# New weights for a planner's order of work, and the maxima's transpose padded to 128 columns

## The chip, the cores and the metric

The kernel runs on the 8 cores of one Trainium2 chip as one program, each core with its share of the work. What is measured is device time in microseconds (us) of the slowest core, the lower the better.

## What is computed

Two transformer-like blocks with residuals over x of 2 batches x 1024 tokens x 128 features:

```
x = x + attn0(layernorm(x)) + lora_ffn(layernorm(x))   # attn0: 4 layers, 16 heads of 8,
                                                       # relative positions, causal, FF 512
x = x + attn1(layernorm(x)) + moe(layernorm(x))        # attn1: 16 heads of 64, causal
                                                       # moe: 8 experts, top 2, and a shared one
```

In each of the 4 layers of attn0: `scores = (q k^T + rel_shift((q+u) r^T)) * 8**-0.5`, a causal mask, softmax, times v, the output projection, then layernorm, gelu and two dense matmuls of 512.

## The kernel before

Four cores work on one batch; every core computes the 4 layers of attn0 for the whole batch and its own share of attn1 and the experts. The 1024 tokens are 4 chunks (c) of 256. A layer and chunk together are k = 0 to 15. A unit u is a layer, a chunk and a group of 4 heads; there are 64. The work is cut into named steps, and every engine walks through the same list of steps, PLAN, and carries out its part of each; the list thus sets each engine's order and that of the DMA queue on SyncE (SP).

The steps of a chunk ahead of attention: N1 (layernorm on VectorE), L1 (transposes on TensorE), Q and KV (projections), S1T, S1, S1R, S2, S2R (q, k and the position terms are split into three bf16 parts; S1 and S2 are copies on ScalarE), SW (the three parts are stored to DRAM by SP, one SW for each part), SR (three loads of the stacks `qst` and `kst` from there), POSR (four loads of position rows). IN, ROT and DENSE are input loads. Of a unit: A (first pass of scores, L1075, L1079, with the mask's matmul L1084; VectorE reduces each to maxima, L1460), MS (the two halves of the maxima are merged, and GpSimd splits them into two bf16 parts `mxs`, L834 and L837), M (TensorE transposes them, L1091), M2 (VectorE copies them to `nm`, L1477, and SP stores 2 rows into `qst`), B (second pass of scores with the maxima subtracted, L1106, L1112; ScalarE's exponential, L908), PV (probabilities times values, L1132, 9 columns of output a head, placed 32 columns apart), E and T (the context is copied out and transposed back, L1141). Behind the last unit of a chunk: X, O, N2, L2, F1 (L1163), F2 (L1173). After the last layer a second plan is made for attn1 and the experts (S, EX, TP, CV, XA, XT, UP, DN, Y).

PLAN comes from a small list scheduler, in_order (L140 on). It keeps a model time for each engine, and of all steps whose inputs are placed it takes the one with the smallest key: the earliest model start, less what HEAD_START and BY_CHUNK say for the kind of step, rounded to TICK = 0.051 us; between equal keys the smaller URGENCY decides. TILED says which kinds of step use TensorE in another tiling (PV, S, CV), and a change costs the model RETILE = 0.1 us. M is not among them.

The maxima's parts lie in a buffer of 16 columns a unit, and M reads these 16 as the stationary operand:

```python
mxs = sb("mxs", [P, ABUF, 2, GH * TPC], BF16)
pe.transpose(b.bitcast(BF16)[0:2 * GH * TPC, 0:P], mxs[:, u % ABUF].rearrange("p x m -> p (x m)"), ...
```

Of the kernel before, what the change touches and what calls it, by code (L numbers as in the profile page):

```python
# [18 lines left out]
BF16 = mybir.dt.bfloat16  # L19
ALU = mybir.AluOpType  # L20
# [3 lines left out]
P = 128  # L24
CORES = 8
NB, S, D = 2, 1024, 128
# [80 lines left out]


TICK = 0.051
URGENCY = {'A': 1.42, 'B': 1.89, 'PV': 2.79, 'T': 2.87, 'E': 0.46, 'M': 4.1, 'M2': 1.07, 'S': 0.56, 'EX': 2.51, 'TP': 2.42, 'CV': 2.7, 'XA': 2.13, 'XT': 2.64, 'UP': 2.24, 'DN': 0.39, 'ROUTE': 1.58, 'WT': 1.97, 'Y': 0.82}  # L110
FIRST = 0.461
FIRST_STEPS = ("N1", "L1", "Q", "KV", "S1T", "S1", "S1R", "S2", "S2R", "SW", "SR")
HEAD_START = {'T': 0.49, 'X': 0.47, 'O': 0.08, 'N2': 0.71, 'L2': 0.37, 'F1': 0.57, 'F2': 0.17, 'N1': 0.42, 'L1': 1.06, 'KV': 0.09, 'M': 0.18, 'E': 0.49, 'S': -0.36, 'EX': 0.21, 'CV': -0.06, 'XA': 0.31, 'XT': -0.3, 'UP': 0.35, 'DN': 0.04, 'ROUTE': -1.11, 'WT': -0.11, 'Y': -0.85}


BY_CHUNK = {'A': [0, 0, 0, 0], 'B': [0.01, 0, 0, 0], 'PV': [-0.21, 0, 0, 0.09], 'M': [0, 0, 0, 0], 'T': [0, 0, 0, 0], 'Q': [-0.0, 0.21, 0.39, 0], 'N1': [0, 0, 0.21, 0], 'F1': [0, 0.01, 0, 0], 'O': [0, 0.09, 0, 0]}
STACK_IN = 4.0
ROW_IN = 1.92
HOLD = 0.2
# [4 lines left out]
def chunk_of(name):  # L124

    return name[1] // NG % NC if name[0] in ("A", "B", "PV", "M", "T") else name[1] % NC
# [6 lines left out]
def in_order(todo, size):  # L133

    placed, free, held, order = {}, {}, {ring: [] for ring in size}, []
    after, tiling = {}, [0]

    def first_start(name):  # L140
        _, parts, deps, ring = todo[name]
        t = max([placed[d] + delay for d, delay in deps], default=0.0)
        t = max(t, free.get(parts[0][0], 0.0))
        if ring and parts[0][0] == "PE" and len(held[ring]) >= size[ring]:
            t = max(t, held[ring][-size[ring]])
        if parts[0][0] == "PE" and TILED.get(name[0], 0) != tiling[0]:
            t += RETILE
        return t

    names = {}  # L150
    for name, (_, _, deps, _) in todo.items():
        missing = {d for d, _ in deps}
        names[name] = len(missing)
        for d in missing:
            after.setdefault(d, []).append(name)
    can = [n for n, m in names.items() if not m]
    def key(name, t):

        if name[0] in BY_CHUNK:
            t -= BY_CHUNK[name[0]][chunk_of(name)]  # L160
        t -= HEAD_START.get(name[0], 0.0) + (FIRST if name[1:2] == (0,) and name[0] in FIRST_STEPS else 0.0)
        return round(t / TICK), URGENCY.get(name[0], todo[name][0]), t

    open_m, banked = {}, 0
    while can:

        blocked = open_m and banked - min(open_m.values()) >= NBANK
        name = min((n for n in can if not (blocked and todo[n][3] == "bank")), key=lambda n: key(n, first_start(n)))
        _, parts, _, ring = todo[name]
        t = first_start(name)  # L170
        for i, (engine, time) in enumerate(parts):
            t = max(t, free.get(engine, 0.0))
            if i and engine == "PE" and TILED.get(name[0], 0) != tiling[0]:
                t += RETILE
            if engine == "PE":
                tiling[0] = TILED.get(name[0], 0)
            if ring and engine == "PE" and len(held[ring]) >= size[ring]:
                t = max(t, held[ring][-size[ring]])
            t = free[engine] = t + time
            t += HOLD  # L180
            if ring and i and parts[i - 1][0] == "PE":
                held[ring].append(t)
        if ring and parts[-1][0] == "PE":
            held[ring].append(t + ENDED)
        placed[name] = t
        order.append(name)
        if name[0] == "M":
            open_m[name[1]] = banked
        if name[0] == "M2":
            del open_m[name[1]]  # L190
        banked += ring == "bank"
        can.remove(name)
        for n in after.get(name, ()):
            names[n] -= 1
            if not names[n]:
                can.append(n)
    assert len(order) == len(todo)
    return order
# [204 lines left out]
def build(nc, x_d, wall_d, vc_d, vb_d, wt_d, fb_d, ld_d, da_d, lu_d, ua_d, rot_d, pos_d,  # L403
# [3 lines left out]
    with ExitStack() as ctx:  # L407
        def sb(name, shape, dt=F32):
            return ctx.enter_context(nc.sbuf_tensor(name, shape, dt))
# [40 lines left out]
        rstd = sb("rstd", [P, NT])  # L450
        mxa = sb("mxa", [P, ABUF, GH, TPC])
        mxb = sb("mxb", [P, ABUF, GH, TPC])
        mxs = sb("mxs", [P, ABUF, 2, GH * TPC], BF16)
        nm = sb("nm", [2 * GH * TPC, ABUF, P], BF16)
        rz = sb("rz", [P, ABUF, TPC, GH])
        min1 = sb("min1", [P, 2, NU1])
# [54 lines left out]
        def s(name):  # L511
            if name not in names:
                names[name] = ctx.enter_context(nc.semaphore(name))
            return names[name]
# [4 lines left out]
        def fresh(eng, name, value):  # L519

            old = known.get((id(eng), name), 0)
            known[id(eng), name] = max(old, value)
            return value > old
# [260 lines left out]
        def _(pool):  # L784
# [4 lines left out]
            if fresh(pool, "pool_zero", 3):  # L789
# [7 lines left out]
            pool.memset(vst[:, :, :, :, HD0:HD0 + 1].rearrange("p u t h o -> p (u t h) o"), 1.0)\  # L797
                .then_inc(s("ones_set"), 1)
            pool.memset(wtp[:, :, 3 * KFULL:], 0.0).then_inc(s("ones_set"), 1)
            if fresh(pool, "half_set", 1):  # L800
                pool.wait_ge(s("half_set"), 1)

# [18 lines left out]
            for step in PLAN:  # L821
                kind = step[0]
                if kind == "MS":
                    u = step[1]
                    n = MSTEP[step]
                    if u in COMBINED:
                        if fresh(pool, "max_ready", COMBINED[u] + 1):
                            pool.wait_ge(s("max_ready"), COMBINED[u] + 1)
                    else:
                        all_emptied(pool, [("A", u, i) for i in range(len(a_items(UNITS[u][1])))])  # L830
                    if u >= ABUF:
                        filled(pool, ("M", u - ABUF))
                    mx = mxa[:, u % ABUF].rearrange("p h i -> p (h i)")
                    pool.tensor_scalar(mxs[:, u % ABUF, 0], mx, 1.0, None, ALU.mult).then_inc(s("max_parts"), 1)  # L834
                    if fresh(pool, "max_parts", 2 * n + 1):
                        pool.wait_ge(s("max_parts"), 2 * n + 1)
                    pool.tensor_tensor(mxs[:, u % ABUF, 1], mx, mxs[:, u % ABUF, 0], ALU.subtract)\  # L837
                        .then_inc(s("max_parts"), 1)
                if kind in ("SX", "AX"):
                    ln_rstd(step, step[1], 1e-5 if kind == "SX" else 1e-6)  # L840
                if kind in ("O", "F2"):
                    ln_rstd(step, step[1], 1e-6 if kind == "O" or step[1] < NK - NC else 1e-5)
                if kind == "NB1":
                    l, c = divmod(step[1], NC)
                    weights(pool, l)
                    if not l:

                        filled(pool, ("G0", c))
                    add_row(("N1", step[1]), c, l, VB["bo"])
                if kind == "NB2":  # L850
                    add_row(("N2", step[1]), step[1], step[1] // NC, VB["b2"])
                if kind in ("S1T", "S1R", "S2R") and split_engine(step[1]) == "Pool":
                    split_rest(pool, step)
# [153 lines left out]
        def _(pe):  # L1007
# [16 lines left out]
            for step in PLAN:  # L1024
# [60 lines left out]
                    mm.then_inc(s("bank_full"), 1)  # L1085
                if kind == "M":
                    u = step[1]
                    if fresh(pe, "max_parts", 2 * (MSTEP[("MS", u)] + 1)):
                        pe.wait_ge(s("max_parts"), 2 * (MSTEP[("MS", u)] + 1))
                    b = take_bank(pe, step)  # L1090
                    pe.transpose(b.bitcast(BF16)[0:2 * GH * TPC, 0:P], mxs[:, u % ABUF].rearrange("p x m -> p (x m)"),  # L1091
                                 identb[:, :]).then_inc(s("bank_full"), 1)
                if kind == "B":
                    _, u, st = step
                    l, c, g = UNITS[u]
# [19 lines left out]
                if kind == "PV":  # L1115
# [3 lines left out]
                    if st == 0:  # L1119
                        if u == 0:  # L1120
                            if fresh(pe, "context_zero", 1):
                                pe.wait_ge(s("context_zero"), 1)
                            if fresh(pe, "ones_set", 2):
                                pe.wait_ge(s("ones_set"), 2)
                        else:
                            if fresh(pe, "context_out", u):
                                pe.wait_ge(s("context_out"), u)
# [620 lines left out]
```

## Time and profile before

| | |
|---|---|
| time, median of 3 runs | 867.95 us (867.14 to 868.43) |
| profiled execution | 868.02 us |
| its span on the slowest core (1) | 866.2 us |
| spans of the 8 cores | 860.5 to 866.2 us |
| mean granted TensorE clock of the cores | 0.972 to 0.986 |
| busy: TensorE, VectorE, ScalarE, GpSimd | 92%, 68%, 58%, 17% of the span |

PE is TensorE's matmuls, PEld its weight loads, DVE VectorE, ACT ScalarE, POOL GpSimd, SP SyncE (SPq its queue of DMA issues). A row of a timeline has the start, the duration, the engine, the line, the operation with output and inputs, and how many like it follow one another; in brackets the idle time before it and what ended it. A matmul's duration holds its latency in the engine; the distance between two starts is what it costs in a stream. A form such as `128*16 128x128` is a stationary operand of 128 rows and 16 columns, through which 128 columns are streamed.

### The profile page before, as it was taken

How to read it: one execution, taken by the hardware profiler on the slowest of the kernel's cores; microseconds unless marked ns; L12 is line 12 of the kernel's file. 1: busy time of each engine (PE TensorE's matmuls, PEld its weight loads, DVE VectorE, ACT ScalarE, POOL GpSimd, SP SyncE). 2: the span in 40 equal slices, each digit the busy share in tenths (PEclk: the TensorE clock that was granted, in tenths of full speed). 3: DMA queues.
4: the chain of work that ended last, by engine and by line, in shares of the span. 5: the costliest groups of instructions: out<-in, count | busy, mean ns of one | idle time of the engine just before them, and what ended most of it. 6: DMA issues, size and time to landing. Idle time of an engine off the chain costs nothing.

```text
span 866.2 us, 18358 instructions; the slowest of 8 cores (860.5 to 866.2 us)
## 1 busy us (share of the span) xinstructions
PE 795.5 (92%) x7450; PEld 518.5 (60%) x7450; DVE 586.7 (68%) x1433; ACT 501.8 (58%) x730; POOL 147.5 (17%) x295
## 2 busy tenths in 40 slices
PE   3679999999999899999998999999999999888898
PEld 2445556566666555666565556655655667556577
DVE  4778776876686778766876876678887424367543
ACT  2115575666656666566565666656666764466652
POOL 3221122212122221301132212012201101000000
PEclk9969999999999999999999999999999999999999
DMA  4945222303012420020023300220200201000011
GB/s 123 210 112 140 66 58 66 82 2 84 3 50 61 107 76 9 19 67 19 34 73 93 84 2 22 65 98 2 83 2 2 82 1 57 1 1 1 2 54 38
DMA packets 35411, 46.58 MB, mean 54 GB/s; under 512 B 6746, under 2 KB 31216, under 8 KB 32368
## 3 DMA queue, kind: packets, MB, share of 16 engines
q1 hardware_dynamic: 35328, 45.42, 19.7%
q8 instruction: 59, 0.97, 0.5%
q14 instruction: 24, 0.20, 0.1%
HBM read 35.56 MB, written 9.57 MB: 52 GB/s over the span
## 4 chain that ended last, share of the span: by engine, by line
PE 72%; DVE 15%; ACT 5%; DMA 3%; issue 2%; SPq 2%; POOL 1%; DVEq 0%; POOLq 0%; ACTq 0%
PE ctxb L1132 13%; PE scores L1106 13%; PE bank L1075 11%; PE bank L1173 4%; PE scores L1163 4%; DVE mxa L1460 3%; DVE mxb L1460 3%; PE scores L1112 3%; PE bank L1084 3%; PE bank L1314 2%; PE bank L1141 2%; PE scores L1289 2%; ACT prob L908 2%; PE bank L1045 2%; SPq L672 2%
## 5 line engine op out<-in xcount | busy, mean ns | idle before, releaser
L908 ACT ACTIVATE prob<-scores 128x1024 f32<-128x1024 f32 x320 | 289.0, 938 | 170.3 <-PE scores L1106 102.0
L1460 DVE TENSOR_REDUCE mxa<-bank 128x1 f32<-128x512 f32 (+3 forms) x352 | 208.4, 634 | 59.5 <-PE bank L1084 58.4
L1075 PE MATMUL bank<-kst,qst 96*128 96x512 bf16 (+1 forms) x640 | 192.8, 346 | 13.8 <-DVE nm L1477 5.2
L1106 PE MATMUL scores<-qst,kst 98*128 98x256 bf16 (+1 forms) x1280 | 188.9, 262 | 2.2 <-ACT prob L908 1.0
L1460 DVE TENSOR_REDUCE mxb<-bank 128x1 f32<-128x512 f32 x256 | 166.1, 683 | 34.3 <-PE bank L1075 33.0
L1132 PE MATMUL ctxb<-prob,vst 128*9 128x256 f32 (+1 forms) x2560 | 152.9, 359 | 0.0
L1106 PEld LDWEIGHTS scores<-qst,kst 98*128 98x128 bf16 x1280 | 117.7, 98 | 38.3 <-ACT prob L908 5.4
L1075 PEld LDWEIGHTS bank<-kst,qst 96*128 96x128 bf16 x640 | 60.1, 99 | 73.6 <-issue 24.9
L1084 PE MATMUL bank<-identb,bmask 128*128 128x128 bf16 x512 | 101.3, 225 | 0.0
L1132 PEld LDWEIGHTS ctxb<-prob,vst 128*9 128x9 f32 x2560 | 55.7, 90 | 70.1 <-issue 32.0
L1112 PE MATMUL scores<-bmask,identb 128*128 128x256 bf16 x256 | 67.2, 275 | 0.0
L808 POOL TENSOR_SCALAR vare<-mv 128x2 f32<-128x2 f32 x40 | 10.1, 252 | 275.4 <-DVE mv L1379 275.3
L1084 PEld LDWEIGHTS bank<-identb,bmask 128*128 128x128 bf16 x512 | 51.7, 101 | 4.6 <-issue 0.3
L1079 PE MATMUL bank<-kst,qst 96*128 96x128 bf16 x256 | 47.8, 225 | 6.2 <-DMA kst<-scr 5.9
L916 ACT ACTIVATE osb<-ctxb 128x256 f32<-128x256 f32 x64 | 24.5, 383 | 37.9 <-PE ctxb L1132 37.0
L834 POOL TENSOR_SCALAR mxs<-mxa 128x8 bf16<-128x8 f32 x64 | 15.1, 236 | 141.2 <-DVE mxa L1467 94.1
L1173 PE MATMUL bank<-wall,hid 128*128 128x128 f32 x256 | 34.9, 294 | 1.8 <-DVE mxb L1460 0.9
L1390 DVE TENSOR_TENSOR h<-bank,h 128x256 f32<-128x256 f32 x32 | 13.6, 424 | 32.7 <-PE bank L1173 27.6
L1173 PEld LDWEIGHTS bank<-wall,hid 128*128 128x128 f32 x256 | 32.9, 207 | 4.6 <-issue 2.7
L1014 PE MATMUL bank<-ident,xn 128*128 128x128 f32 x72 | 16.1, 307 | 19.6 <-DVE xn L1385 19.0
L1163 PE MATMUL scores<-x2t,wall 128*128 128x256 f32 x128 | 31.9, 392 | 2.1 <-ACT x2t L861 2.0
L819 POOL TENSOR_TENSOR h<-h,vb 128x256 f32<-128x256 f32 x32 | 23.2, 724 | 54.1 <-DVE xn L1385 42.1
(193 smaller groups left out, 1072.4 us busy)
## 6 DMA issues: line engine op xcount, KB each, us to landing
scr<-parts SPq DMA_DIRECT2D x48, 128.0 KB, 2.0
qst<-scr SPq DMA_DIRECT2D x16, 384.0 KB
qst<-scr SPq DMA_DIRECT2D x16, 256.0 KB
wall<-in_moe SPq DMA_DIRECT2D x14, 224.0 KB, 2.6
scr<-parts SPq DMA_DIRECT2D x48, 64.0 KB, 1.9
kst<-scr SPq DMA_DIRECT2D x16, 192.0 KB
wall<-in_wall SPq DMA_DIRECT2D x4, 576.0 KB, 4.9
qst<-scr SPq DMA_DIRECT2D x16, 128.0 KB
```

Of the source, the lines that this page charges most:

```text
L819: pool.tensor_tensor(h[:, span(k), :], h[:, span(k), :], row, ALU.add).then_inc(s("bias_added"), 1)
L908: act.activation(prob[:, e % PBUF, :, 0:w], scores[n % 2][:, :, 0:w], ACT.Exp, scale=SCALE0).then_inc(s("scores_free"), 1)
L916: act.activation(osb[:, u % 2, :], ctxb[:, 0:CW], ACT.Copy).then_inc(s("context_out"), 1)
L1075: mm = pe.matmul(out[:, 0:whole].rearrange("p (j t) -> p j t", t=CW), queries, kst[0:KDOT, l % 2, k0 // CW:(k0 + whole) // CW, head, :], s ...
L1079: mm = pe.matmul(out[:, whole:w], queries, kst[0:KDOT, l % 2, (k0 + whole) // CW, head, 0:w - whole], start=True, stop=not diagonal)
L1084: mm = pe.matmul(out[:, w - P:w], bmask[:, :], identb[:, :], start=False, stop=True)
L1106: mm = pe.matmul(scores[n % 2][:, r, 0:w], kst[0:KMAX, l % 2, st // TPC, g * GH + r, st % TPC * P:(st % TPC + 1) * P], qst[0:KMAX, c, g * ...
L1112: mm = pe.matmul(scores[n % 2][:, r - 1:r + 1, 0:P], identb[:, :], bmask[:, :].unsqueeze(1).to_broadcast([P, 2, P]), start=False, stop=True)
L1132: mm = pe.matmul(ctxb[32 * r:32 * r + HD0 + 1, CW - w:CW], vst[:, l % 2, st, g * GH + r, :], prob[:, n % PBUF, r, 0:w], start=(st == 0), s ...
L1163: mm = pe.matmul(scores[n % 2][:, m, :], wall[:, k // NC % 2, W1 + m * P:W1 + (m + 1) * P], x2t[:, k % 2, :], start=True, stop=True)
L1173: mm = pe.matmul(b[:, x * P:(x + 1) * P], hid[:, m, x * P:(x + 1) * P], wall[:, k // NC % 2, W2 + m * P:W2 + (m + 1) * P], start=(m == 0), ...
L1460: ins = dve.tensor_reduce(out, bank_of(step)[:, 0:n * w].rearrange("p (h t) -> p h t", h=n), AX_X, ALU.max)
```

## The change

Three things. The buffer `mxs` gets 128 columns a unit, of which 16 are written as before and 112 are cleared once by GpSimd at the start; M transposes all 128, in the full tiling, and VectorE still copies 16 rows of the result. TensorE waits for a third set of constants ahead of the first M and the first PV. And the planner's weights are new: small changes in URGENCY, HEAD_START and BY_CHUNK, tables of their own for chunk 0 of layer 0 (CHUNK0), the other chunks of layer 0 (LAYER0) and the last layer (LAYER3), and LINGER, which adds 0.01 us to the key of a step that would change TensorE's tiling. A positive number in the tables makes a step's key smaller, so that it is taken earlier. The order in PLAN is computed anew.

```diff
-URGENCY = {... 'B': 1.89, ... 'TP': 2.42, 'CV': 2.7, ... 'DN': 0.39, ...}
+URGENCY = {... 'B': 1.76, ... 'TP': 2.43, 'CV': 2.8, ... 'DN': 0.85, ...}
-HEAD_START = {... 'O': 0.08, ... 'L2': 0.37, ... 'F2': 0.17, ... 'M': 0.18, ... 'Y': -0.85}
+HEAD_START = {... 'O': 0.1, ... 'L2': 0.26, ... 'F2': 0.15, ... 'M': 0.13, ... 'Y': -0.66}
-BY_CHUNK = {... 'PV': [-0.21, 0, 0, 0.09], ... 'T': [0, 0, 0, 0], ...}
+BY_CHUNK = {... 'PV': [-0.21, 0, 0.02, 0.09], ... 'T': [0, -0.02, 0, 0], ...}
+CHUNK0 = {... 'O': 1.07, ... 'S1': -2.21, ...}        # all others 0.0
+LAYER0 = {... 'S1': 1.2, ... 'SW': 1.91, ...}
+LAYER3 = {... 'M2': 1.11, 'MS': 3.63, ... 'L2': 0.16, ...}
+LINGER = 0.01
...
+        if todo[name][1][0][0] == "PE" and TILED.get(name[0], 0) != tiling[0]:
+            t += LINGER
+        if name[0] in LAYER0:
+            k = name[1] // NG if name[0] in ("A", "B", "PV", "M", "M2", "MS", "E", "T") else name[1]
+            t -= (CHUNK0 if k == 0 else LAYER0 if k < NC else LAYER3 if k >= NK - NC else {}).get(name[0], 0.0)
...
-        mxs = sb("mxs", [P, ABUF, 2, GH * TPC], BF16)
+        mxs = sb("mxs", [P, ABUF, P], BF16)
...
             pool.memset(wtp[:, :, 3 * KFULL:], 0.0).then_inc(s("ones_set"), 1)
+            pool.memset(mxs[:, :, 2 * GH * TPC:], 0.0).then_inc(s("ones_set"), 1)
...
-                    pool.tensor_scalar(mxs[:, u % ABUF, 0], mx, 1.0, None, ALU.mult).then_inc(s("max_parts"), 1)
+                    pool.tensor_scalar(mxs[:, u % ABUF, 0:GH * TPC], mx, 1.0, None, ALU.mult).then_inc(s("max_parts"), 1)
...
-                    pool.tensor_tensor(mxs[:, u % ABUF, 1], mx, mxs[:, u % ABUF, 0], ALU.subtract)\
+                    pool.tensor_tensor(mxs[:, u % ABUF, GH * TPC:2 * GH * TPC], mx, mxs[:, u % ABUF, 0:GH * TPC], ALU.subtract)\
...
                 if kind == "M":
                     u = step[1]
+                    if u == 0:
+                        if fresh(pe, "ones_set", 3):
+                            pe.wait_ge(s("ones_set"), 3)
...
-                    pe.transpose(b.bitcast(BF16)[0:2 * GH * TPC, 0:P], mxs[:, u % ABUF].rearrange("p x m -> p (x m)"),
-                                 identb[:, :]).then_inc(s("bank_full"), 1)
+                    pe.transpose(b.bitcast(BF16)[:, 0:P], mxs[:, u % ABUF, :], identb[:, :]).then_inc(s("bank_full"), 1)
...
-                            if fresh(pe, "ones_set", 2):
-                                pe.wait_ge(s("ones_set"), 2)
+                            if fresh(pe, "ones_set", 3):
+                                pe.wait_ge(s("ones_set"), 3)
```

The comment behind CHUNK0 is this text's; the tables are cut to their entries that are not zero.

## Rows read from the trace of the kernel before

**Rows 1.** The page: busy time by engine, and the chain that ended last.
```profile
PE 795.5 (92%) x7450; PEld 518.5 (60%) x7450; DVE 586.7 (68%) x1433; ACT 501.8 (58%) x730; POOL 147.5 (17%) x295
...
PE 72%; DVE 15%; ACT 5%; DMA 3%; issue 2%; SPq 2%; POOL 1%; DVEq 0%; POOLq 0%; ACTq 0%
```

**Rows 2.** Busy time by stretch: PE, PEld, DVE, ACT, POOL, then clock, DMA share, GB/s.
```profile
0.00:60.00 60.00, 33.55 (x161) 21.68 (x162) 37.98 (x107) 9.34 (x15) 19.36 (x47) 0.88 0.66 160
...
100.00:680.00 580.00, 555.31 (x5628) 351.70 (x5628) 430.86 (x1004) 366.72 (x483) 114.69 (x223) 0.99 0.19 50
```

**Rows 3.** Timeline of PE around one maxima's transpose (L1091).
```profile
375.03 0.22 PE L1079 MATMUL bank<-kst,qst 96*128 96x128 bf16 x1
375.09 0.22 PE L1084 MATMUL bank<-identb,bmask 128*128 128x128 bf16 x1
375.24 0.22 PE L1091 MATMUL bank<-identb,mxs 128*16 128x128 bf16 x1
375.39 0.28 PE L1106 MATMUL scores<-qst,kst 98*128 98x128 bf16 x2
```

**Rows 4.** The maxima's tile: duration ns min/median/max, first and last start us.
```profile
L1091 PEld LDWEIGHTS bank<-identb,mxs x64: 85/86/90, 54.7 to 676.9; 128*16 128x16 bf16 x64
```

**Rows 5.** Timeline of PE around a block of context matmuls (L1132).
```profile
201.59 0.22 PE L1084 MATMUL bank<-identb,bmask 128*128 128x128 bf16 x1
201.74 1.05 PE L1132 MATMUL ctxb<-prob,vst 128*9 128x256 f32 x16
202.72 0.28 PE L1075 MATMUL bank<-kst,qst 96*128 96x256 bf16 x1
```

**Rows 6.** Timeline of PE: four context matmuls ahead of a maxima's transpose.
```profile
219.79 0.40 PE L1132 MATMUL ctxb<-prob,vst 128*9 128x256 f32 x4
220.01 0.22 PE L1091 MATMUL bank<-identb,mxs 128*16 128x128 bf16 x1
```

**Rows 7.** The chain that ended last, from 100 to 680 us, by line.
```profile
by line: PE ctxb L1132 17.3%; PE scores L1106 16.9%; PE bank L1075 14.1%; DVE mxb L1460 5.1%; DVE mxa L1460 4.9%; PE bank L1173 4.3%; PE scores L1163 4.1%; PE scores L1112 3.3%; PE bank L1084 3.2%; PE bank L1141 2.8%; issue 2.0%; ACT prob L
```

**Rows 8.** Groups of weight loads: count, busy us, mean ns, idle us before them.
```profile
L1084 PEld LDWEIGHTS bank<-identb,bmask 128*128 128x128 bf16 x512 | 51.7, 101 | 4.6 <-issue 0.3
```

**Rows 9.** Timeline of POOL at the start.
```profile
2.62 0.32 POOL L799 MEMSET wtp<- 128x202 bf16 x1
3.94 0.23 POOL L808 TENSOR_SCALAR vare<-mv 128x2 f32<-128x2 f32 x1 [0.99 <-DVE mv L1379]
```

**Rows 10.** Timeline of SP's queue, 25 to 36 us.
```profile
25.27 2.60 SPq L672 DMA_DIRECT2D kst<-in_pos  x4
27.91 0.89 SPq L672 DMA_DIRECT2D scr<-parts  x2
...
29.50 2.19 SPq L672 DMA_DIRECT2D scr<-parts  x4
...
32.59 0.53 SPq L672 DMA_DIRECT2D qst<-scr  x1
...
35.50 0.57 SPq L672 DMA_DIRECT2D qst<-scr  x1
```

**Rows 11.** Timeline of ACT: step S1 of chunk 1.
```profile
24.88 0.84 ACT L892 ACTIVATE parts<-w 128x768 bf16<-128x768 f32 x1 [4.84 <-DVE w L598]
```

**Rows 12.** Timeline of DVE: step S2R of chunk 1.
```profile
28.64 0.93 DVE L610 TENSOR_TENSOR parts<-w,parts 128x768 bf16<-128x768 f32 x1
```

**Rows 13.** The chain that ended last, 14 to 64 us: start, us, what.
```profile
30.13 4.21 DMA scr<-parts
...
36.12 8.48 DMA kst<-scr
```

**Rows 14.** Busy time by stretches of 2 us, columns as in rows 2.
```profile
30.00:32.00 2.00, 1.81 (x12) 1.03 (x9) 1.54 (x4) 0.15 (x1) 0.43 (x1) 1.00 1.03 257
...
46.00:48.00 2.00, 2.00 (x10) 0.83 (x9) 2.00 (x5) 0.00 (x0) 0.00 (x0) 0.50 0.26 80
```

**Rows 15.** Timeline of PE: the first pass of chunk 1 begins.
```profile
44.65 0.28 PE L1075 MATMUL bank<-kst,qst 96*128 96x256 bf16 x1 [2.10 <-DMA kst<-scr]
```

More of the change, by code:

```diff
@@ L109 @@
 TICK = 0.051
-URGENCY = {'A': 1.42, 'B': 1.89, 'PV': 2.79, 'T': 2.87, 'E': 0.46, 'M': 4.1, 'M2': 1.07, 'S': 0.56, 'EX': 2.51, 'TP': 2.42, 'CV': 2.7, 'XA': 2.13, 'XT': 2.64, 'UP': 2.24, 'DN': 0.39, 'ROUTE': 1.58, 'WT': 1.97, 'Y': 0.82}
+URGENCY = {'A': 1.42, 'B': 1.76, 'PV': 2.79, 'T': 2.87, 'E': 0.46, 'M': 4.1, 'M2': 1.07, 'S': 0.56, 'EX': 2.51, 'TP': 2.43, 'CV': 2.8, 'XA': 2.13, 'XT': 2.64, 'UP': 2.24, 'DN': 0.85, 'ROUTE': 1.58, 'WT': 1.97, 'Y': 0.82}
 FIRST = 0.461
 FIRST_STEPS = ("N1", "L1", "Q", "KV", "S1T", "S1", "S1R", "S2", "S2R", "SW", "SR")
-HEAD_START = {'T': 0.49, 'X': 0.47, 'O': 0.08, 'N2': 0.71, 'L2': 0.37, 'F1': 0.57, 'F2': 0.17, 'N1': 0.42, 'L1': 1.06, 'KV': 0.09, 'M': 0.18, 'E': 0.49, 'S': -0.36, 'EX': 0.21, 'CV': -0.06, 'XA': 0.31, 'XT': -0.3, 'UP': 0.35, 'DN': 0.04, 'ROUTE': -1.11, 'WT': -0.11, 'Y': -0.85}
-BY_CHUNK = {'A': [0, 0, 0, 0], 'B': [0.01, 0, 0, 0], 'PV': [-0.21, 0, 0, 0.09], 'M': [0, 0, 0, 0], 'T': [0, 0, 0, 0], 'Q': [-0.0, 0.21, 0.39, 0], 'N1': [0, 0, 0.21, 0], 'F1': [0, 0.01, 0, 0], 'O': [0, 0.09, 0, 0]}
+HEAD_START = {'T': 0.49, 'X': 0.47, 'O': 0.1, 'N2': 0.71, 'L2': 0.26, 'F1': 0.57, 'F2': 0.15, 'N1': 0.42, 'L1': 1.06, 'KV': 0.09, 'M': 0.13, 'E': 0.49, 'S': -0.36, 'EX': 0.21, 'CV': -0.06, 'XA': 0.31, 'XT': -0.3, 'UP': 0.35, 'DN': 0.04, 'ROUTE': -1.11, 'WT': -0.11, 'Y': -0.66}
+BY_CHUNK = {'A': [0, 0, 0, 0], 'B': [0.01, 0, 0, 0], 'PV': [-0.21, 0, 0.02, 0.09], 'M': [0, 0, 0, 0], 'T': [0, -0.02, 0, 0], 'Q': [-0.0, 0.21, 0.39, 0], 'N1': [0, 0, 0.21, 0], 'F1': [0, 0.01, 0, 0], 'O': [0, 0.09, 0, 0]}
+CHUNK0 = {'A': 0.0, 'B': 0.0, 'PV': 0.0, 'M': 0.0, 'M2': 0.0, 'MS': 0.0, 'E': 0.0, 'T': 0.0, 'X': 0.0, 'O': 1.07, 'N2': 0.0, 'L2': 0.0, 'F1': 0.0, 'F2': 0.0, 'N1': 0.0, 'L1': 0.0, 'Q': 0.0, 'KV': 0.0, 'S1': -2.21, 'S2': 0.0, 'S2R': 0.0, 'SW': 0.0, 'SR': 0.0}
+LAYER0 = {'A': 0.0, 'B': 0.0, 'PV': 0.0, 'M': 0.0, 'M2': 0.0, 'MS': 0.0, 'E': 0.0, 'T': 0.0, 'X': 0.0, 'O': 0.0, 'N2': 0.0, 'L2': 0.0, 'F1': 0.0, 'F2': 0.0, 'N1': 0.0, 'L1': 0.0, 'Q': 0.0, 'KV': 0.0, 'S1': 1.2, 'S2': 0.0, 'S2R': 0.0, 'SW': 1.91, 'SR': 0.0}
+LAYER3 = {'A': 0.0, 'B': 0.0, 'PV': 0.0, 'M': 0.0, 'M2': 1.11, 'MS': 3.63, 'E': 0.0, 'T': 0.0, 'X': 0.0, 'O': 0.0, 'N2': 0.0, 'L2': 0.16, 'F1': 0.0, 'F2': 0.0, 'N1': 0.0, 'L1': 0.0, 'Q': 0.0, 'KV': 0.0, 'S1': 0.0, 'S2': 0.0, 'S2R': 0.0, 'SW': 0.0, 'SR': 0.0}
+LINGER = 0.01
 STACK_IN = 4.0
```

## The prediction

> **What bounds the kernel now.** I read the page's first part and its chain of waits first [rows 1]. TensorE (PE) is busy 92% of the span, and 72% of the chain that ended last lies on it, 15% on VectorE (DVE). The table by stretches [rows 2] then divides the span: in the first 60 us PE is busy for 33.55 and the DMA engines carry 66%; in the 580 us from 100 to 680, where attention and dense layers run mixed, PE is busy 95.7% and DVE 74%; a separately ordered tail ends the span. So a saving on PE counts in the middle almost in full, as long as the wait behind it is not DVE's, and the start-up is a matter of one DMA queue.
>
> **How matmuls are to be read.** A duration on PE holds its latency; what a matmul costs in a stream is the distance from its start to the next start. In [rows 3] a score matmul that streams 128 bf16 columns starts at 375.03 and the mask's at 375.09: 0.06 us is the price of 128 columns between two full-size matmuls.
>
> **1. The maxima's transpose (M), 64 times.** Its stationary operand has 16 columns [rows 4], its neighbours have 128. In [rows 3] it starts 0.15 after the mask matmul (375.09 to 375.24), where 0.06 would do, and the next score matmul starts 0.15 after it (375.24 to 375.39), again for 0.06. So going down to 16 columns costs 0.09 and coming back 0.09 to 0.10, 0.19 us together. The other 9-column matmuls, the context's, show the same toll: a mask matmul to the first of them takes 201.59 to 201.74 = 0.15 [rows 5]. With 128 columns M is like its neighbours and the toll goes. The Trainium skill, page TensorEngine Tiling (Array Packing), section Tiling Modes, says that changing the tiling mode drains the engine; that is the mechanism that these distances agree with, and the sum is the rows' own.
>
> Counted through PE's timeline, 39 of the 64 M stand between full-size matmuls on both sides, as in [rows 3], and there is one pair of M between such. The first six M (54.7 to 57.1 us) come one by one behind GpSimd (POOL) and gain nothing; five of the 39 are followed by idle time or lie off the chain. That leaves 35 tolls on the chain: 35 x 0.19 = 6.65 us. The rest stand beside the context matmuls (PV). There M already has the narrow tiling, and one switch remains whichever size M has. Four PV and the step to M take 219.79 to 220.01 = 0.22 [rows 6]; sixteen PV and the step to full size take 201.74 to 202.72 = 0.98 [rows 5], so the last four about 0.98 - 3 x 0.22 = 0.32. A full-size M behind PV therefore costs 0.10 more ahead of it and 0.09 less behind it. The eight M behind PV and the five ahead of PV lose an estimated 0 to 0.05 each: +0.4 us, bounds 0 and +0.7.
>
> Not all of 6.65 stays. PE that arrives earlier will wait longer where DVE's reductions hold its banks. In 100 to 680 us eight lines of PE alone are 66% of the chain, the two reductions 10% [rows 7]. I take 0.8 of it, bounds 0.66 (those eight lines' share) and 1: **-5.3 us, -4.4 to -6.65**.
>
> The pad's own price: M's weight load reads 128 columns, not 16. The 16-column load lasts 86 ns [rows 4], the 128-column load of the mask 101 ns [rows 8], and loads of 101 ns are hidden in a stream whose starts are 0.06 apart [rows 3], so 0; uncovered it would be 64 x 15 ns = 1.0 us. The Trainium skill, page TensorE: Matmul & The Clock Gate, section Step-by-step, says of weight loads that "Timing scales with column count P"; that rule speaks against padding, but the trace shows 15 ns for eight times the columns, and the price by the rows remains the 1.0 us above at worst. DVE's copy still reads 16 partitions, and GpSimd writes the same 2 x 8 columns.
>
> **2. The new memset.** GpSimd clears 8 x 112 bf16 per partition behind its last memset. That one took 0.32 us for 202 elements and starts at 2.62 [rows 9]; so at most 1.6 ns an element; with 0.1 of it fixed (an estimate) it is 1.1 ns, and 896 elements need 1.1 us, from about 2.85 to 3.95. The next GpSimd work, the first layernorm's variance, starts at 3.94 and is on the path of the start. At 1.6 ns an element it would be 1.4 us and end near 4.3. Taken **+0.1, bounds 0 and +0.4**. The added wait of M and PV for the third set of constants finds it long done (first M at 54.7 us [rows 4]).
>
> **3. The start-up's order on the SyncE queue (SP).** The weights that move here are of the steps S1 and SW. For chunk 0 S1's weight is -2.21, later; the steps that pass it in the list are of other engines, and ScalarE's own order stays: 0. For chunks 1 to 3 SW (the store of q, k parts to DRAM) is 1.91 earlier. Before, SP issues after chunk 0's stack: x of chunk 3, four position loads at 25.27 to 27.87, then SW(1,0) at 27.91 [rows 10] though ScalarE had its part ready at 24.88 + 0.84 = 25.72 [rows 11], then SW(1,1), SW(1,2), dense weights, and SR(1,..) from 32.59, the last from 35.50 [rows 10]. By the planner's rule (key = earliest start minus head start), SW(1,0) to SW(1,2) now pass the position loads, and SP stands waiting for the first part till 25.72 and for the third till DVE's split ends at 28.64 + 0.93 = 29.57 [rows 12]. Then SR(1,0), rotation, dense weights, the position loads (their key comes before SR(1,1)'s, which waits 3.0 model us for its store), SR(1,1), SR(1,2). The third store then ends near 29.57 + 1.1 (half of the 2.19 that two stores, four DMAs, took) = 30.7. Behind it come what stood between 29.50 + 2.19 = 31.69 and 35.50 before (dense weights and two SR, with waits: 3.8), the rotation (28.80 to 29.50: 0.7) and the positions, 2.6: the last SR begins at 37.8, or near 36.8 if the waits of about 1 us in the 3.8 have run out by then. That is +1.3 to +2.3. What is queued behind the waiting stores is those position loads and SR(1,..), and PE waits for them: chunk 1's stack landed at 36.12 + 8.48 = 44.6, on the chain [rows 13]. For: chunk 0's stack, which competed with the position loads, lands earlier, and the DMA engines' share is 1.03 at 30 to 32 us [rows 14], so that a later issue costs less than its delay. Taken **+0.6, bounds -1.0 and +2.3**.
>
> **4. The rest of the order.** LINGER adds 0.01 to a step that would switch PE's tiling; with keys rounded to 0.051 it turns about one close choice in five. There are 151 blocks of PV in PE's timeline, and a block costs two switches, 0.19 us. If 8 of them merge, -1.5 us; bounds 0 and 20 merged, -3.8. In the last layer M2 comes 1.11 and MS 3.63 earlier, so that M2's two stores may pass a stack load on SP; O of the first chunk 1.07 earlier; L2, F2, B and the tail's TP, CV, DN, Y move a little. PE has few waits of its own there, and DVE does the same reductions; I see no sign: 0, bounds -2 and +2. Taken together **-1.5, bounds -4 and +2**.
>
> **Sum.** -5.3 + 0.4 + 0.1 + 0.6 - 1.5 = -5.7 us. The profiled execution took 868.02 us (span 866.2 on the slowest core), the median of the runs is 867.95, so both stand for the same: 868.0 - 5.7 = **862.3 us**.
>
> **Rivals.**
> (a) Most of the toll comes back (chance 0.15). The bank ring has three banks, which mostly DVE's reductions empty. If the chain behind each M soon goes through a DVE reduction, only a third of 6.65 stays: -2.2, with the other terms at 0: 865.8 us. For it: the reductions' 10% of the chain [rows 7]. Against: PE's share is six times that.
> (b) The reorder gains more than I grant (0.2). The ends of 1 and 4: -6.65 and -3.8, with +0.5 for the neighbours and the memset, is -9.95: 858.1 us. For: the two switches of 151 blocks are 29 us of PE time. Against: LINGER is a fifth of a tick.
> (c) The change does not do what it says (0.05): the toll belongs to the transpose and not to its 16 columns. Then only terms 2 to 4 act, -0.8: 867.2. Against: PV, no transpose, pays the same 0.09 on entering.
> (d) Slower than before (0.05): the SP queue at the start. Place: SW(1,0..2) ahead of the position loads and these ahead of SR(1,1). If SP also has to wait for a store's landing before the loads behind it, as in the 4.21 us of the chain [rows 13], stack 1 is late by that and by the 2.6 of the position loads, 6.8 us; and PE's granted clock, 0.50 at 46 to 48 us [rows 14] after PE had stood still for 2.10 us up to 44.65 [rows 15], stays low for as much longer, and work of 2.6 us at full clock then takes 5.2: another 2.6. It decides once it is above 6.3, the other terms' sum; 868.0 - 6.3 + 6.8 + 2.6 = 871.1 us. Against: the durations of [rows 10] give 1.3 to 2.3, not 6.8.
>
> **Chances.** Forecast with its bounds 0.55, (a) 0.15, (b) 0.2, (c) 0.05, (d) 0.05. A measurement of this kernel tells about 0.2%, 1.7 us, from no change. Faster by more than that: the forecast, (b), nearly all of (a): 0.87. Within: (c) and a part of (a): 0.08. Slower: 0.05. The range leaves out (c), (d) and the far half of (b): 858.8 to 866.0.
>
> **What would show it.** M with 128 columns, starting 0.06 behind a mask matmul and followed at 0.06. Fewer than 151 PV blocks. The variance step near 4.0 us. The start's last stack load later by 1.3 us or more on SP. PE's work from 60 us on shorter by 6 us. If the middle keeps its length, term 1 fails; if SP's last SR(1,..) starts after 40 us, (d).

## The result and the profile after

The changed kernel takes 865.52 us (median, 863.48 to 866.45), the kernel before 868.39 us beside it. The ratio is 0.9957, 95% interval 0.9941 to 0.9972: 3.7 us (0.43%) faster, where 5.7 us was forecast. The time lies in the range 858.8 to 866.0, near its upper end. The profiled execution took 866.06 us, its slowest core 864.3 us. One more execution of the changed kernel, in a slower state in which four cores were granted a lower clock, took 961.74 us; such executions are left out here and below.

The page: busy time by engine and the chain that ended last, of the changed kernel, beside [rows 1].

```profile
PE 785.6 (91%) x7450; PEld 517.1 (60%) x7450; DVE 586.3 (68%) x1433; ACT 501.8 (58%) x730; POOL 149.1 (17%) x296
...
PE 68%; DVE 18%; ACT 6%; DMA 2%; SPq 2%; issue 2%; POOL 1%; DVEq 0%; POOLq 0%; ACTq 0%
```

The same number of matmuls is done in 9.9 us less of busy PE, and PE's share of the chain falls from 72% to 68% while DVE's rises from 15% to 18%.

PE's timeline around a maxima's transpose of the changed kernel, beside [rows 3], and the transpose's weight loads (duration ns min/median/max, first and last start), beside [rows 4].

```profile
387.03 0.22 PE L1094 MATMUL bank<-identb,bmask 128*128 128x128 bf16 x1
387.09 0.22 PE L1104 MATMUL bank<-identb,mxs 128*128 128x128 bf16 x1
387.14 0.49 PE L1118 MATMUL scores<-qst,kst 98*128 98x256 bf16 x3
```

```profile
L1104 PEld LDWEIGHTS bank<-identb,mxs x64: 95/98/105, 59.5 to 677.2; 128*128 128x128 bf16 x64
```

0.06 us on either side, for 0.15 and 0.15. The toll is gone, and the loads of 98 ns (86 before) are hidden. But the same row says that the first M starts at 59.5 us, for 54.7. So I cut each core's timeline at four events, the first second-pass score matmul, the last context matmul, the first score matmul of the second plan and the end; all figures are medians of the eight cores, in us.

| kernel | first score | from there to the last context matmul | to the second plan's first score | to the end |
|---|---|---|---|---|
| before | 58.4 | 651.3 | 34.4 | 118.7 |
| changed | 61.7 | 644.7 | 36.2 | 118.7 |

The start lost 3.3 us, the two stretches behind it gained 4.8 us together, and the tail is unchanged.

Each line of such a table is one execution. Five kernels of this study give PE the same order of matmuls (the changed one and four below), and their middles range from 642.6 to 644.8 us. The traces show where: between 450 and 471 us at least half of the cores of the other four have a stretch of 3.4 us or more at a granted clock of 0.50 (seven of eight cores in the changed kernel), and only two cores of the one with 642.6 have it. So 2 us in such a middle can be chance.

SP's queue at the start of the changed kernel, beside [rows 10]:

```profile
25.64 0.88 SPq L681 DMA_DIRECT2D scr<-parts  x2
26.56 0.43 SPq L681 DMA_DIRECT2D h<-in_x  x1
27.51 2.84 SPq L681 DMA_DIRECT2D scr<-parts  x4
30.39 0.51 SPq L681 DMA_DIRECT2D qst<-scr  x1
...
32.92 2.57 SPq L681 DMA_DIRECT2D kst<-in_pos  x4
...
37.31 0.76 SPq L681 DMA_DIRECT2D kst<-scr  x1
```

It is the order that term 3 worked out: the stores of chunk 1's parts ahead, the position loads between the first and the second stack load, the last stack load at 37.31 for 36.12. What it did to the DMA engines stands in the stretches of 2 us (columns as in rows 2; the share is next to last), and to chunk 1's stack in the chain and in PE's timeline, beside [rows 13] and [rows 15].

```profile
28.00:30.00 2.00, 0.84 (x9) 0.84 (x10) 1.42 (x5) 0.00 (x0) 1.22 (x2) 0.50 0.76 221
30.00:32.00 2.00, 1.53 (x8) 0.69 (x6) 1.64 (x4) 0.26 (x1) 0.32 (x1) 0.50 0.35 102
32.00:34.00 2.00, 1.64 (x4) 1.33 (x5) 0.16 (x1) 0.31 (x1) 0.00 (x0) 0.50 0.65 168
```

```profile
37.31 11.94 DMA kst<-scr
```

```profile
49.30 0.40 PE L1085 MATMUL bank<-kst,qst 96*128 96x256 bf16 x1 [7.24 <-DMA kst<-scr]
```

The engines' share is 0.35 at 30 to 32 us, where it was 1.03 [rows 14]. The stack that took 8.48 us to land takes 11.94, and PE stands still for 7.24 us instead of 2.10.

The new memset, in POOL's timeline beside [rows 9], is where it was expected, and the variance starts at 3.94 as before:

```profile
2.89 0.84 POOL L809 MEMSET mxs<- 128x896 bf16 x1
3.94 0.23 POOL L818 TENSOR_SCALAR vare<-mv 128x2 f32<-128x2 f32 x1 [0.20 <-DVE mv L1391]
```

### The profile page after: what moved, and what is told of

Read it like the earlier page. It is cut to its first block, busy times and chain, and to the rows that moved or that the text cites. A ratio compares the mean times of both kernels' runs of the same rounds, so it can differ in the third digit from the quotient of the medians.

```text
span 864.3 us, 18367 instructions; the slowest of 8 cores (858.7 to 864.3 us)
## 1 busy us (share of the span) xinstructions
PE 785.6 (91%) x7450; PEld 517.1 (60%) x7450; DVE 586.3 (68%) x1433; ACT 501.8 (58%) x730; POOL 149.1 (17%) x296
## 4 chain that ended last, share of the span: by engine, by line
PE 68%; DVE 18%; ACT 6%; DMA 2%; SPq 2%; issue 2%; POOL 1%; DVEq 0%; POOLq 0%; ACTq 0%
PE ctxb L1144 13%; PE scores L1118 11%; PE bank L1085 10%; DVE mxb L1472 5%; DVE mxa L1472 3%; PE scores L1175 3%; PE bank L1185 3%; PE scores L1124 3%; PE bank L1094 2%; PE bank L1326 2%; ACT prob L918 2%; DVE xn L1397 2%; PE scores L1301 2%; PE bank L1153 2%; PE bank L1055 2%; SPq L681 2%
## 5 line engine op out<-in xcount | busy, mean ns | idle before, releaser
L1085 PEld LDWEIGHTS bank<-kst,qst 96*128 96x128 bf16 x640 | 60.7, 98 | 78.1 <-issue 23.8
L1089 PEld LDWEIGHTS bank<-kst,qst 96*128 96x128 bf16 x256 | 25.7, 101 | 11.6 <-DMA kst<-scr 6.0
```

The source lines that it names most:

```text
L1085: mm = pe.matmul(out[:, 0:whole].rearrange("p (j t) -> p j t", t=CW), queries, kst[0:KDOT, l % 2, k0 // CW:(k0 + whole) // CW, head, :], s ...
L1089: mm = pe.matmul(out[:, whole:w], queries, kst[0:KDOT, l % 2, (k0 + whole) // CW, head, 0:w - whole], start=True, stop=not diagonal)
```

## The experiments

### The two halves of the change

The pad alone, on the kernel before:

```diff
-        mxs = sb("mxs", [P, ABUF, 2, GH * TPC], BF16)
+        mxs = sb("mxs", [P, ABUF, P], BF16)
...
+            pool.memset(mxs[:, :, 2 * GH * TPC:], 0.0).then_inc(s("ones_set"), 1)
...
+                    pe.transpose(b.bitcast(BF16)[:, 0:P], mxs[:, u % ABUF, :], identb[:, :]).then_inc(s("bank_full"), 1)
```

> The kernel before with the padded maxima's buffer alone (memset, 128-column transpose, the two waits); the planner and so the order of work are those of before. Theory P (the toll of the narrow transpose, four fifths of it kept): the stretch from the first second-pass score matmul to the last context matmul, 651.3 us by the median of the cores before, is 5 us shorter, the start and the tail stay within 0.5 us, the time falls by 5 us (0.6%), and M starts 0.06 us behind its neighbour. Rival R (most of the toll comes back as waits on VectorE's reductions): the stretch is 2 us shorter or less and the change's gain lies in the new order. The start must not lengthen by 3.3 us here as it did in the full change; if it does, the new memset is at fault and not the DMA queue.

Measured: 0.9938 of before (0.9914 to 0.9963), 5.4 us. First score at 57.9, the middle 646.5, then 34.4 and 118.7. The gain is 4.8 us in the middle and grows through it: 1.5 us at half of the context matmuls, 3.7 at three quarters. Theory P holds, R falls, and the start is no later with the memset in it.

The order alone, on the changed kernel:

```diff
-                    pe.transpose(b.bitcast(BF16)[:, 0:P], mxs[:, u % ABUF, :], identb[:, :]).then_inc(s("bank_full"), 1)
+                    pe.transpose(b.bitcast(BF16)[0:2 * GH * TPC, 0:P], mxs[:, u % ABUF, 0:2 * GH * TPC], identb[:, :]).then_inc(s("bank_full"), 1)
```

> The changed kernel, but M reads only the 16 columns that hold maxima: the new order without the full tiling. Theory P: the toll of 0.19 us is back at some 44 M, so 5 to 7 us more than the changed kernel, about 869 to 871, slower than the kernel before by 0.1 to 0.4%, because the new order's start is 3.3 us longer and its middle no more than 1.5 us shorter. Rival R: the new order by itself is as fast as the changed kernel, 865 to 866 us.

Measured: 1.0037 of before (1.0023 to 1.0051), slower by 3.2 us, as theory P had it. First score at 60.2, middle 650.9, then 36.2. Against the changed kernel the two middle stretches are 6.2 us longer, for 44 M between full-size matmuls in this order: 44 x 0.19 = 8.4, three quarters of it kept. So the whole gain is the pad's, and the new order as a whole, its queue at the start included, gives some of it back.

### Which widths pay the toll

The pad alone, with M reading 64 and with M reading 96 of the 128 columns:

```diff
-                    pe.transpose(b.bitcast(BF16)[:, 0:P], mxs[:, u % ABUF, :],
+                    pe.transpose(b.bitcast(BF16)[0:64, 0:P], mxs[:, u % ABUF, 0:64],
```

```diff
-                    pe.transpose(b.bitcast(BF16)[:, 0:P], mxs[:, u % ABUF, :],
+                    pe.transpose(b.bitcast(BF16)[0:96, 0:P], mxs[:, u % ABUF, 0:96],
```

> As the pad alone, but M reads 64 of the 128 columns. If the toll belongs to a narrower tiling of the array and not to the 16 columns or to the transpose, M still starts 0.15 us behind a mask matmul and the next starts 0.15 behind it, 0.06 with 128 columns. If the toll grows or shrinks with the columns, the distances lie between. The time is then that of the kernel before within 1 us.

> The pad alone, with 96 of the 128 columns read. If the tiling goes by size class and 96 columns already need the whole array, M starts 0.06 us behind a mask matmul and the next starts 0.06 behind it, as with 128; with 64 columns it was 0.15 and 0.18. If anything under 128 is a tiling of its own, 0.15.

PE's timeline with 64 columns:

```profile
374.07 0.22 PE L1085 MATMUL bank<-identb,bmask 128*128 128x128 bf16 x1
374.22 0.24 PE L1095 MATMUL bank<-identb,mxs 128*64 128x128 bf16 x1
374.40 0.28 PE L1076 MATMUL bank<-kst,qst 96*128 96x256 bf16 x1
```

With 96 columns:

```profile
375.21 0.22 PE L1085 MATMUL bank<-identb,bmask 128*128 128x128 bf16 x1
375.27 0.22 PE L1095 MATMUL bank<-identb,mxs 128*96 128x128 bf16 x1
375.33 0.27 PE L1076 MATMUL bank<-kst,qst 96*128 96x256 bf16 x1
```

64 columns pay on entering as 16 do (0.15) and a little more on leaving (0.18 for 0.15); 96 columns pay nothing.

Beside the context matmuls 64 columns pay as well: behind four of them M starts 0.31 behind the last block's start, as with 128 columns, and the next matmul 0.18 behind M, which was 0.15 with 16 and 0.07 with 128. By these distances 64 columns share a tiling with neither neighbour. The stretches say the same: the middle is 653.9 us with 64 columns and 646.8 with 96, for 651.3 before and 646.5 with 128. The times, one execution each, were 869.98 and 870.74 us, the second on another chip, where the kernel before took 871.35 us for 869.13 on the first; with 96 columns the median core's span was 860.9 us for 863.9 before, and one slow core, at 869.0, made the time. By the Trainium skill, page TensorEngine Tiling (Array Packing), section Tiling Modes, column tiles are 32, 64 or 128 wide; 96 columns fit only the widest, and the rows agree.

### The start's queue

The changed kernel with the old order of SP's queue, and the kernel before with the new one:

```diff
+def ahead(step, of):
+    PLAN.remove(step)
+    PLAN.insert(PLAN.index(of), step)
+
+
+ahead(("IN", 3), ("SW", 1, 0))
+ahead(("POSR", 0, 1), ("SW", 1, 0))
+ahead(("ROT", 3), ("SW", 1, 1))
+ahead(("DENSE",), ("SR", 1, 0))
+ahead(("SR", 2, 0), ("SW", 2, 2))
```

```diff
+behind(("IN", 3), ("SW", 1, 0))
+behind(("ROT", 3), ("SR", 1, 0))
+behind(("DENSE",), ("ROT", 3))
+behind(("POSR", 0, 1), ("DENSE",))
+behind(("SR", 2, 0), ("SW", 2, 2))
```

> The changed kernel with five entries of the step list put back in the place they had before: x of chunk 3 and the position loads of chunk 1 ahead of chunk 1's first store, the rotation, the dense weights, and one stack load of chunk 2. Only the order on SyncE's queue differs, and up to the first context matmuls all other engines have the same order in both kernels. Theory Q (the queue's order made the start longer, by emptying the DMA engines at 28 to 34 us and then filling them while chunk 1's stack is under way): chunk 1's first pass starts near 44.7 us again (49.3 on the slowest core in the changed kernel), the first second-pass score matmul at 58.4 (61.7 by the median), and the time is 3.3 us under the changed kernel's, about 862. Rival (the start is set by the granted clock, or by chance among the cores): first second-pass score stays at 61 to 62 and the time does not move by more than 1 us.

> The kernel before (narrow transpose, old weights) with five entries of its step list moved so that SyncE's queue has the changed kernel's order up to the position loads of chunk 3; no other engine's order changes. Theory Q (the queue's order alone costs the start its 3.3 us): the first second-pass score matmul at 61.7 us by the median of the cores instead of 58.4, the time 3.3 us (0.4%) over the kernel before, and the DMA engines' share falls under 0.7 between 30 and 34 us as in the changed kernel. Rival: the delay appears only together with the padded buffer's memset or the new order of other engines; then the start stays at 58 to 59 us.

Measured with the old queue: 0.992 of before (0.990 to 0.994), 3.2 us under the changed kernel by the ratios; first score at 58.3, middle 642.6, then 36.2 and 118.7. Chunk 1's first pass starts at 44.5 us by the median of the cores, as before (44.5), for 48.0 in the changed kernel. Measured with the new queue on the kernel before: 1.0036 (1.0010 to 1.0062), 3.1 us slower. Its first pass of chunk 1 starts at 47.1 and its first score comes at 60.5 by the median, 63.4 on the latest core: 2.2 us late, where 3.3 was expected. In this execution two cores took over 10 us more than the others behind the start. The DMA engines' share and the chain at the start of that kernel:

```profile
30.00:32.00 2.00, 1.72 (x12) 1.12 (x10) 1.12 (x3) 0.00 (x0) 0.76 (x2) 0.50 0.45 130
32.00:34.00 2.00, 1.34 (x5) 0.94 (x4) 0.68 (x2) 0.56 (x1) 0.00 (x0) 0.50 0.40 107
```

```profile
37.83 10.17 DMA kst<-scr
```

And in the changed kernel with the old queue, on its slowest core:

```profile
30.00:32.00 2.00, 1.95 (x14) 1.58 (x14) 1.49 (x4) 0.00 (x0) 0.47 (x1) 0.50 0.92 283
32.00:34.00 2.00, 1.35 (x4) 1.02 (x4) 0.45 (x1) 0.56 (x1) 0.00 (x0) 0.50 0.97 230
```

```profile
36.79 8.58 DMA kst<-scr
```

The queue's order alone makes the start late, both ways round; in this theory Q holds. The first score comes at 61.7, 60.5 and 60.2 us in the three kernels with the new queue (the third is the order alone), and at 57.4 to 59.4 in the seven with the old one, so the price is 2 to 3 us. The rivals fall: this last core was granted half the clock from 28 to 34 us, where the core of [rows 14] had 1.00 at 30 to 32, and its first pass of chunk 1 still started at 45.4; and the pad's memset alone left the first score at 57.9. That the gap in the DMA engines' use is what makes the stack land late is theory Q's reading of it: both kernels with the gap have the longer landing, but no run closed the gap alone, and which of the five moved entries costs the time is not separated. The changed kernel with the old queue has the lowest ratio of the study.

I then tried to carry this on: the dense weights (576 KB) behind chunk 1's stack, and with and without that, chunk 3's position loads behind the sixth unit's maxima.

```diff
-ahead(("DENSE",), ("SR", 1, 0))
+ahead(("DENSE",), ("SW", 2, 0))
```

```diff
+PLAN.remove(("POSR", 0, 3))
+PLAN.insert(PLAN.index(("M2", 5)) + 1, ("POSR", 0, 3))
```

> The changed kernel with the old order of the queue at the start, and the dense weights (576 KB) issued behind chunk 1's stack and chunk 2's position loads instead of ahead of chunk 1's stack. If the DMA engines' load is what chunk 1's stack waits for between 36 and 44.7 us, 576 KB less at some 220 GB/s lets it land up to 2.6 us earlier, and the time is 1 to 2.6 us under that with the old order of the queue alone (0.992 of before), the best so far. If the stack's landing hangs on its own small rows and not on the load, nothing moves (0.992 again, within 1 us).

> As the kernel with the dense weights late, and the position loads of chunk 3 (four DMAs, 2.5 us of the queue, ahead of the first maxima's stores there) behind the sixth unit's maxima. If in that kernel the queue and these loads took the place of chunk 1's stack as what the first second-pass score matmul waits for, the maxima's transpose stays near 53.2 us and the first score matmul comes 3 us behind it instead of 5.5, at 56 us by the median of the cores, and the time is 2 to 3 us (0.3%) under 0.9926 of before. If it was the wait for chunk 2's stack or the load of the DMA engines, nothing moves.

> The same move of chunk 3's position loads on the kernel with the old order of the queue at the start, dense weights in their old place. There chunk 1's stack still sets the first transpose (54.6 us), 3.7 us ahead of the first score matmul; the maxima's rows land in 1.8 to 2.3 us. A gain of 1 us at most is expected (0.991), and less than with both moves, if the two waits stand one behind the other.

The dense weights late: 0.9926 (0.9905 to 0.9948), no gain over 0.992. Chunk 1's stack did come sooner (PE's wait for it is under 1 us on seven of the eight cores, its first pass at 42.7 us for 44.5, the first M at 53.2 for 54.6), but the first score matmul stays at 58.7. The chain of its slowest core ahead of that matmul:

```profile
53.15 0.75 SPq L693
53.95 0.56 SPq L693
54.56 0.66 SPq L693
55.26 0.49 SPq L693
55.79 0.68 SPq L693
56.52 3.99 DMA qst<-nm
60.56 0.61 PE scores L1130 x2
```

Four position loads stand in the queue ahead of the first maxima's rows, and the rows then take 3.99 us to land, for 2.15 in the kernel with the old queue. With the position loads moved as well, the first score matmul comes at 57.5 us with either place of the dense weights, about 1 us sooner, not 2.7. The times are 0.9943 (0.9925 to 0.9961) and 0.9945 (0.9929 to 0.9961): no gain, and no loss that is clear of the intervals either. Their middles, 644.8 and 644.1 us, are that of the kernel with the dense weights late (644.8) and of the changed kernel. The stretch behind is 37.4 us for 36.2; but these two ran on the other chip, where the 96-column kernel shows 35.6 in it for 34.4 of the pad alone, the same 1.2 us with the order of work unchanged.

### The rest of the order

Both on the changed kernel with the old queue:

```diff
-LINGER = 0.01
+LINGER = 0.0
```

```diff
-LAYER3 = {... 'M2': 1.11, 'MS': 3.63, ...}
+LAYER3 = {... 'M2': 0.0, 'MS': 0.0, ...}
```

> The changed kernel with the old order of the queue at the start and LINGER = 0. The planner's list then has 154 blocks of context matmuls instead of 147. By term 4 of the prediction (0.19 us a block) the middle is 7 x 0.19 = 1.3 us longer than with LINGER (642.6 us by the median of the cores): 644, and the time 0.15% more, 0.9935. If the order matters by what it makes wait and not by its switches, the time differs by some other amount, in either direction, by up to 3 us.

> The changed kernel with the old order of the queue at the start and the last layer's weights of MS and M2 at zero. TensorE's order is the same up to the last quarter. Prediction's term 4 gave these 0 us. In the changed kernel the stretch from the last context matmul to the first score matmul of the second plan is 36.2 us for 34.4 before, the stretch ahead of it shorter. If the early maxima pull the last units together, the time without them is 1 to 3 us more (0.993 to 0.995); if they do nothing, 0.992 as with them.

Without LINGER: 1.0123 (1.0102 to 1.0144), 17.6 us more than with it, where 1.3 was expected from seven more blocks of context matmuls. Seen from the first score, PE is 3.6 us ahead of the same kernel with LINGER at its 4500th matmul and 10.6 us behind it at the 4800th: 14 us in one place, of the 19.5 by which this middle (662.1) is longer; the rest comes later. Its stretches of 5 us there:

```profile
525.00:530.00 5.00, 4.16 (x42) 2.58 (x39) 4.95 (x11) 0.84 (x1) 1.58 (x5) 1.00 0.37 111
530.00:535.00 5.00, 3.44 (x25) 2.43 (x26) 4.72 (x12) 0.00 (x0) 2.02 (x6) 0.83 0.29 86
535.00:540.00 5.00, 3.39 (x15) 2.66 (x14) 1.91 (x6) 0.00 (x0) 2.16 (x4) 0.50 0.01 2
540.00:545.00 5.00, 4.60 (x25) 3.34 (x26) 2.05 (x4) 2.16 (x3) 0.00 (x0) 0.50 0.16 44
```

PE's timeline there, and the longest wait of the window (total, times, longest):

```profile
532.16 0.49 PE L1216 MATMUL bank<-lws,lw 50*128 50x128 f32 x2 [0.29 <-DVE mxa L1484]
533.08 1.03 PE L1043 MATMUL bank<-lw,x0t 128*128 128x128 f32 x4 [0.43 <-DVE lw L1545]
534.75 0.29 PE L1116 MATMUL bank<-identb,mxs 128*128 128x128 bf16 x1 [0.63 <-POOL mxs L859]
...
537.93 1.23 PE L1043 MATMUL bank<-lw,x0t 128*128 128x128 f32 x4 [0.77 <-DVE nm L1501]
540.40 1.03 PE L1130 MATMUL scores<-qst,kst 98*128 98x256 bf16 x4 [1.24 <-DMA qst<-nm]
```

```profile
ACT prob L930 <- PE scores L1130: 18.9, 4, 14.9
```

In this order all second-pass scores that could run have run; ScalarE waits 14.9 us for the next, while first-pass scores, low-rank matmuls (L1216, L1043) and five M go through PE, most of them waiting for another engine, until the maxima's rows land at 540.4. The granted clock, 1.00 to 530 us, falls to 0.50 while PE is busy for 3.4 of 5 us. PE is idle for 4.4 of the 20 us shown, and of the 8.0 us that it is busy at half the clock from 535 to 545 some 4 go to the clock (an estimate); that is over half of the 14 us, and the rest is not accounted for. A hole, and its price is not in the number of switches.

Without the last layer's MS and M2 weights: 0.9969 (0.9954 to 0.9984), 4.3 us more. Middle 649.4, then 34.1: together 683.5 for 678.8. But PE's order first differs at its 4603rd matmul, near 525 us, and there this execution is already 2.9 us behind the one with the weights (the changed kernel, with the same order up to there, is 2.1 behind it too). So the last layer's share is about 2 us by the traces, within the expected 1 to 3; the times say 4.3, and what the rest is stays open.

## Why the prediction came out as it did

The time fell within the range, and the sign is right. The steps:

**Term 1, the toll (-5.3, with +0.4 beside the context matmuls): right.** 5.4 us by the pad alone (3.2 to 7.5), 4.8 in its middle; forecast -4.9. 4.8 + 0.4 of 6.65 is 0.78 kept, for 0.8. Beside PV the pieces were right too: M behind four PV starts 0.31 behind the last block's start for 0.20 before, and its next, a score matmul, 0.07 behind M for 0.15. Rivals (a) and (c) fall with it.

**Term 2, the memset (+0.1): right.** 0.84 us for 896 elements, 0.9 ns each; the variance starts at 3.94 in both.

**Term 3, the queue (+0.6, bounds -1.0 and +2.3): this is the step that failed.** The order of the entries and the delay of the last stack load were right (37.31 - 36.12 = 1.2 us). The price was 3.3 us in the median core's start and 3.2 and 3.1 by the two ratios, above the upper bound; by the first scores of all kernels it is 2 to 3 us, about the bound or above it.

The sentence at fault is that "a later issue costs less than its delay" since the DMA engines were busy. It is the reverse: for a last stack load issued 1.2 us later, chunk 1's first pass starts 2.7 to 3.6 us later by the median of the cores. Before, the engines had a share of 0.87 to 1.07 from 24 to 40 us; in the changed kernel SP waits 1.2 us for ScalarE's part and 1.1 for VectorE's with ready loads behind them. From 28 to 34 us the shares of 0.76, 0.35 and 0.65 leave 2 x (0.24 + 0.65 + 0.35) = 2.5 us of all engines unused. If that work is then done while chunk 1's stack is under way, it accounts for 2.5 of the 3.5 us by which the stack takes longer to land (11.94 for 8.48); the other 1 us is not accounted for. The prediction had the queue's delay and left out what the wait does to the engines behind it. Rival (d) had the place right, but its own mechanism, a wait on SP for a landing, did not occur, and its 6.8 us were not reached.

**Term 4, the rest (-1.5): the sum is near by luck, the mechanism was wrong.** The changed kernel with the old queue against the pad alone is 0.992 to 0.9938, 1.6 us, and the intervals overlap. By the stretches from first score to the second plan it is 2.1 us (678.8 for 680.9), but the changed kernel itself, with the same order of matmuls, has 680.9: between 0 and 2 us, then, and not shown to be a gain. With the narrow M it is nothing: the order alone is 1.0037 of before, the new queue alone 1.0036. Nor are blocks merged as I had it: PE's timeline has 148 blocks of context matmuls for 151, worth 0.6 us, not 8 fewer. Single weights that I gave 0 or 1.5 us are worth 2 to 4 us (MS and M2 in the last layer) and 17.6 us (LINGER); as all together come to so little, the other new weights must cost about as much without them, which no run tested. Rival (b), a gain from saved switches, falls.

Together, by the ratios: the pad with its neighbours and its memset -5.4, the queue +3.2, the rest -1.6, which is -3.8; 3.7 (2.4 to 5.1) was measured. The last two come from one kernel between the pad alone and the change, so that the sum has to come out. But the queue's term has a second run beside it (3.1), and so has the pad's: on the new order it is worth 6.9 us (0.9957 for 1.0037), with 44 tolls for 39. The forecast of 5.7 was 2 us too large: the queue cost 2.6 us more than forecast, and the pad gave 0.6 more. That the time still fell within the range owes something to that.

## What to carry over

A small matmul in a narrow tiling between full-size ones paid twice here, and padding it past 64 columns cost nothing where its weights load under a neighbour; read the toll from the distances between starts, and count only the places where both neighbours are full-size. Before a store that must wait is moved ahead of loads that are ready, ask what the DMA engines do meanwhile: here an issue 1.2 us later made the start 2 to 3 us longer. A planner's small weight can be worth far more than its direct saving, by the hole it opens or closes somewhere (17.6 us for 1.3), so compare orders by their stretches. And before a difference of 2 us between two stretches is explained, compare kernels whose order is the same there.

## What the runs showed that I had not expected

A tiling of 64 columns costs more on leaving than one of 16, 0.18 for 0.15 us to the next start, and pays beside 9-column matmuls too, while 96 columns cost as little as 128 between full-size matmuls. The stack took 8.5 and 8.6 us to land where the DMA engines' share was 0.92 or more from 30 to 34 us, and 10.2 and 11.9 us with shares of 0.35 to 0.65 there. And an idle stretch of the order costs more than itself: without LINGER the granted clock was at 0.50 from 535 to 545 us, behind it.
